# A fused four-block kernel on one Trainium2 core: gathers of 16 batches issued during the expert tiles, the second dense layer of the graph block one slot later, and a score row made by transposes

## The chip, the cores and the metric

The kernel runs on one core of a Trainium2 chip, in one launch. The metric is the device time of an execution in microseconds. The profile is of one execution of the same program; its engines are PE (matmul), DVE (vector), ACT (activation), POOL (GpSimd) and SP (which here only issues DMAs).

## What is computed

x has 64 batches of 128 tokens with 128 features. Four residual blocks follow each other, each on a layer-normed x. The third is the one that the change is about; the second hands it its input.

```python
x = x + L0_gnn(layernorm(x))     # graph attention with 8 heads
x = x + L0_ffn(layernorm(x))     # shared expert + 2 of 8 private experts per token
x = x + L1_gnn(layernorm(x))     # below
x = x + L1_ffn(layernorm(x))     # half of the tokens of each batch, by a rank
def gat(inp, adj, W, a):
    h = inp @ W
    f1, f2 = h @ a[:F, 0], h @ a[F:, 0]
    e = leaky_relu(f1[:, :, None] + f2[:, None, :], 0.2)
    if adj is not None: e = where(adj > 0, e, -9e15)
    return elu(softmax(e, axis=2) @ h)
def L1_gnn(x):
    out = relu(x @ mlp1_w + mlp1_b)                       # "dense 1", 256 wide
    out = elu(gat(relu(out), None, W_fc, a_fc)) + out     # first attention
    out = relu(out @ mlp2_w + mlp2_b)                     # "dense 2", 128 wide
    return relu(elu(gat(relu(out), adj, W_hand, a_hand)) + out)   # second attention
```

## The kernel before, in words

All is float32 unless said. The stages follow each other with a barrier between them: set-up and the first attention block (to about 281 us of the span), the experts (`experts_phase`, to 645), the combine with the graph block (`combine_graph_phase`, 648 to 982), the last FFN.

**Experts.** In the shared stage PE runs the shared expert over 16 groups of 4 batches, while DVE works out, for each token, its two experts and the row ("slot") that it gets in a table sorted by expert; POOL then scatters the normed tokens of each batch to these rows of `slot_rows_in` in HBM, 128 scatters in all (L1283). The rows are cut into 71 tiles of 256. A tile is loaded by SP, transposed, run through its expert's two layers, and stored by SP to `slot_rows_out`. The tiles are processed in the order of `needs`, the last of the eight chunks (of 8 batches) from which they hold rows, so that the first can start while later chunks are still scattered. `y_ok` counts the tiles whose result DVE has written. `xn_all` and `xnT_all` hold the normed tokens in SBUF, and from the tiles on the first 24 batches' places of `xnT_all` serve as tile buffers.

**Combine and graph.** A token's two expert results are gathered back by POOL, one gather of 128 rows for each batch and choice (`pool_gather`, L1548), into two buffers `y_slot` that live only in this phase. 16 groups of 4 batches run through a software pipeline. Its stages are n (combine with the weights and statistics), a (normalise, transpose, dense 1), b (first attention up to the scaled softmax), c (its product, ELU, residual, dense 2), d (second attention) and e (output). In slot g each engine does one stage of each of six groups: n of group g+4, a of g+3, b of g+2, c of g+1, d of g and e of g-1. Slots run from -4 to 16, and each engine works in the order in which `pe_slot`, `act_slot`, `dve_slot` and the POOL block write them; nothing is reordered, and engines meet only at semaphores. The group's steps that are spoken of later:

- combine (L1558) and normalisation (L1579) on DVE, the transposes (L1589) on PE.
- h1 (L1619): the projection of 4 batches, 256 columns of features and one of f1 scores. f2 (L1627): the row of f2 scores, broadcast to all partitions by two matmuls with a weight `w_f2_fc` that repeats one column 128 times. Score sum (L1641, ACT), leaky ReLU (L1648) and maximum on DVE, exp (L1656) on ACT, reciprocal (L1662) on DVE, scaling (L1667) on POOL, transposes (L1675) on PE.
- the product (L1690), ELU on ACT and DVE (last step: the maximum, L1713), the residual add into `u1` on POOL (L1718), dense 2 (L1725) into the PSUM tile `rr`, its ReLU on ACT (L1731).
- second attention: projection (L1739), and at its end transposes of dense 2's result, again into `rr` (L1802). Output: t2 (L1842), s2 (L1846), which reads `rr`, and the add to x (L1851), on DVE.

`rr` has one buffer, and so has `u1`: dense 2 of a group waits until s2 of the group two earlier has read `rr`, and the residual add of a group waits until dense 2 of the group before it has read `u1`:

```python
def pe_c_dense(pe, g):
    wait(pe, s["s2_ok"], g - 1)
    wait(pe, s["r2_ok"], g)
    wait(pe, s["u1_ok"], g + 1)
def pool_c_residual(pool, g, p):
    wait(pool, s["r2_ps"], g)
    wait(pool, s["t1_ok"], g + 1)
```

Of the kernel before, what the change touches and what calls it, by code (L numbers as in the profile page):

```python
# [8 lines left out]
I32 = mybir.dt.int32  # L9
# [247 lines left out]
def head_attention_phase(nc, k, a):  # L257
# [8 lines left out]
    with ExitStack() as ctx:  # L266
# [514 lines left out]
        with nc.Block() as block:  # L781
            @block.sync
            def _(sp):
# [57 lines left out]
def persistent(nc, ctx):  # L841
# [14 lines left out]
    k.w_f2_fc = sb("w_f2_fc", [P, 2, P])  # L856
# [24 lines left out]
    k.slots_zeroed = ctx.enter_context(nc.semaphore("slots_zeroed"))  # L881
    k.zero_dmas = 9
# [52 lines left out]
USED = 4096.0  # L935

# [11 lines left out]
def experts_phase(nc, k, a):  # L948

    with ExitStack() as ctx:  # L950
# [42 lines left out]
        pool_fence = sb("r_pool_fence", [P, CHUNKS])  # L993

# [25 lines left out]
        scattered = [sem(f"m_scattered{p}") for p in range(2)]  # L1020
        x_in = [sem(f"m_x_in{q}") for q in range(U)]
# [203 lines left out]
        with nc.Block() as block:  # L1225
# [29 lines left out]
            def _(pool):  # L1255
# [5 lines left out]
                pool.iota(j_end[:], [[0, 1]], base=TILE, channel_multiplier=TILE, allow_small_or_imprecise_dtypes=True)  # L1261
                pool.iota(tile_far[:], [[1, TILES]], base=-int(FAR), channel_multiplier=0,
# [25 lines left out]
                pool.memset(pool_fence[:, CHUNKS - 1:CHUNKS], 0.0).then_inc(s["arrived"], 1)  # L1288

# [49 lines left out]
            def _(dve):  # L1339
# [85 lines left out]
                dve.tensor_copy(payload[:, 0:EXPERTS, 2], needs[:])  # L1425
                fold(dve.scalar_tensor_tensor(marked[:], valid[:], -FAR, place[:], ALU.mult, ALU.add))
# [12 lines left out]
                dve.tensor_copy(k.tile_table[:, 0:TILES], counts[0:3, 184:184 + TILES])  # L1439
                dve.wait_ge(k.experts_loaded, 16 * k.expert_dmas)  # L1440
# [10 lines left out]
                dve.tensor_copy(k.w_f2_fc[:], fold_1[:, :, 1:2].to_broadcast([P, 2, P]))  # L1451
# [20 lines left out]
def combine_graph_phase(nc, k):  # L1472
# [10 lines left out]
    with ExitStack() as ctx:  # L1483
# [10 lines left out]
        y_slot = [sb(f"y{c}", [P, BATCHES, D]) for c in range(TOPK)]  # L1494
# [141 lines left out]
        def act_b_sum(act, g, p):  # L1636
# [97 lines left out]
        def pe_d_h2(pe, g, p):  # L1734
            wait(pe, s["h1_ok"], full(lambda n: n * GB, g, 1))
# [7 lines left out]
        def pe_d_f2(pe, g, p):  # L1743
            wait(pe, s["y1_ok"], full(lambda n: n, g, 1))
# [118 lines left out]
        def pe_slot(pe, g, half, p, on):  # L1863
# [450 lines left out]
```

## Time and profile before

| | us |
|---|---|
| median of 3 runs | 1118.62 |
| lowest, highest | 1110.05, 1119.38 |
| the profiled execution: its time | 1118.37 |
| its span, first to last instruction | 1116.7 |
| PE busy | 978.3 |
| DVE busy | 739.4 |
| ACT busy | 674.0 |
| POOL busy | 477.6 |

A busy time is a sum over all stages; which engine ends last in a stage is read from that stage's rows. The 1.7 us between the execution's time and its span lie around the program.

### The profile page before, as it was taken

What the parts mean: (1) busy time and instruction counts of PE and PEld (TensorE: products, weight loads), DVE (VectorE), ACT (ScalarE), POOL (GpSimd) and SP (SyncE); (2) the same over time, 40 slices, a digit from 0 to 9 for tenths busy, and PEclk for the clock granted to TensorE, in tenths of its full rate; (3) what the DMA queues carried; (4) which work ended last, traced back from release to release, by engine and by line L of the source; (5) the groups of instructions that cost most, each with busy time, mean ns of one, the idle gap of its engine ahead of it and who ended that gap; (6) DMA issues with size and microseconds to landing.
All of it is one profiled execution on the core that took longest, in us unless ns stands there. A gap on an engine that the chain in (4) does not pass through costs nothing. (4 is left out here: it accounts for less than half of the span.)

```text
span 1116.7 us, 25162 instructions
## 1 busy us (share of the span) xinstructions
PE 978.3 (88%) x7980; PEld 818.8 (73%) x7980; DVE 739.4 (66%) x2234; ACT 674.0 (60%) x1670; POOL 477.6 (43%) x474
## 2 busy tenths in 40 slices
PE   1788999998999999999999925899999998459998
PEld 1577888887577799999999913566666665349997
DVE  4688988885650145555555423588898895569998
ACT  4445666654433456666666612788888887467773
POOL 2554566651065554544300056677767712011111
PEclk9988999997899999999999966999999999679999
DMA  7901010111623137666665411011110100001111
GB/s 202 375 5 40 32 44 38 38 40 71 177 63 123 51 108 206 205 203 203 191 190 173 122 45 48 28 37 30 31 36 27 34 3 1 1 1 38 29 38 48
DMA packets 91705, 94.14 MB, mean 84 GB/s; under 512 B 16336, under 2 KB 69712, under 8 KB 90448
## 3 DMA queue, kind: packets, MB, share of 16 engines
q1 hardware_dynamic: 71936, 50.40, 14.4%
q10 hardware_dynamic: 11472, 25.63, 7.9%
q0 software_dynamic: 8192, 16.79, 4.9%
q8 instruction: 55, 0.90, 0.3%
q14 instruction: 50, 0.41, 0.1%
HBM read 52.54 MB, written 33.96 MB: 77 GB/s over the span
## 5 line engine op out<-in xcount | busy, mean ns | idle before, releaser
L1548 POOL DMA_INDIRECT g_y<-slot_rows_out,slots x128 | 128.7, 1005 | 143.5 <-SPq L1977 94.4
L1283 POOL DMA_INDIRECT slot_rows_in<-xn_all,slots x128 | 126.7, 990 | 135.5 <-DMA slot_rows_in<-xn_all,slots 92.4
L1170 ACT ACTIVATE s_hT<-s_hp,expert 128x256 f32<-128x256 f32 x284 | 111.2, 475 | 51.0 <-PE s_hp L1161 51.0
L1183 PE MATMUL s_yp<-w_experts,s_hT 128*128 x1136 | 138.0, 275 | 0.0
L1183 PEld LDWEIGHTS s_yp<-w_experts,s_hT 128*128 128x128 f32 x1136 | 132.8, 192 | 0.0
L1191 DVE TENSOR_TENSOR xnT_all<-s_yp,expert 128x256 f32<-128x256 f32 x71 | 30.1, 424 | 116.0 <-PE s_yp L1183 116.0
L489 DVE SCALAR_TENSOR_TENSOR l_mi<-l_sbc,mT 128x512 bf16<-128x512 f32 x128 | 84.3, 669 | 5.3 <-PE l_sbc L480 4.3
L1159 PE MATMUL s_hp<-e_xh,e_wh 128*128 128x256 f32 x284 | 86.0, 303 | 0.0
L1082 ACT ACTIVATE s_hT<-s_hp,b_shared 128x512 f32<-128x512 f32 x64 | 44.0, 687 | 65.7 <-PE s_hp L1065 64.2
L1161 PE MATMUL s_hp<-e_xh,e_wl 128*128 128x256 f32 x284 | 80.2, 282 | 0.0
L1160 PE MATMUL s_hp<-e_xl,e_wh 128*128 128x256 f32 x284 | 80.2, 282 | 0.0
L1141 ACT CAST e_wh<-expert 128x512 fp32r<-128x512 f32 x71 | 43.9, 619 | 44.0 <-issue 44.0
L1619 PE MATMUL g_hh<-w_fc,g_r1T 128*128 128x257 f32 x256 | 64.9, 400 | 4.0 <-ACT g_h L1634 3.1
L1718 POOL TENSOR_TENSOR g_u<-g_t,g_r1T 128x1024 f32<-128x1024 f32 x16 | 42.1, 2631 | 53.1 <-DVE g_t L1713 53.1
L2112 POOL TENSOR_TENSOR f_wd<-f_wb,ident 128x512 f32<-128x512 f32 x16 | 21.3, 1334 | 100.2 <-ACT f_wb L2106 100.2
L1073 PEld LDWEIGHTS s_yp<-w_shared,s_hT 128*128 128x128 f32 x512 | 59.5, 192 | 6.3 <-issue 6.2
L1065 PE MATMUL s_hp<-xnT_all,w_shared 128*128 128x512 f32 x128 | 60.4, 618 | 1.5 <-PEq L89 1.5
L1619 PEld LDWEIGHTS g_hh<-w_fc,g_r1T 128*128 128x128 f32 x256 | 48.5, 199 | 17.3 <-ACT g_h L1634 8.7
L1073 PE MATMUL s_yp<-w_shared,s_hT 128*128 128x128 f32 x512 | 60.0, 276 | 0.0
L2157 PE MATMUL f_yp<-w_last,f_hT 128*128 128x128 f32 x512 | 59.6, 275 | 0.0
L2157 PEld LDWEIGHTS f_yp<-w_last,f_hT 128*128 128x128 f32 x512 | 58.4, 192 | 0.1
L1558 DVE SCALAR_TENSOR_TENSOR x_tok<-g_y,weights,x_tok 128x128 f32<-128x128 f32 x128 | 47.2, 429 | 14.6 <-DMA g_y<-slot_rows_out,slots 14.4
(323 smaller groups left out, 2633.9 us busy)
## 6 DMA issues: line engine op xcount, KB each, us to landing
expert<-expert_rows ACTq DMA_DIRECT2D x65, 322.0 KB, 3.3
slot_rows_in<-zeros SPq DMA_DIRECT2D x9, 1024.0 KB, 12.5
xnT_all<-slot_rows_in SPq DMA_DIRECT2D x71, 128.0 KB, 3.6
slot_rows_out<-xnT_all SPq DMA_DIRECT2D x71, 128.0 KB, 2.4
xn_all<-l_xr SPq DMA_DIRECT2D x16, 256.0 KB, 2.3
xnT_all<-l_rT SPq DMA_DIRECT2D x16, 256.0 KB, 2.3
out_dram<-f_ot SPq DMA_DIRECT2D x16, 256.0 KB, 2.3
w_experts<-in_L_ffn_W2p_dram SPq DMA_DIRECT2D x8, 256.0 KB, 3.9
```

Source lines behind the costliest of these rows:

```text
L489: ins = dve.scalar_tensor_tensor(mi[:, b % 2, 4 * h:4 * h + 4, :], sbc[:, h, :].rearrange("p (q i) -> p q i", q=4), 0.0, k.mT[:].unsqueeze ...
L1065: pe.matmul(hp[:, c, :], k.w1_shared[:, c * P:(c + 1) * P], k.xnT[:, bass.ds(g * GB, GB), :], start=True, stop=True).then_inc(s["sh_ps"], 1)
L1073: ins = pe.matmul(yp[p][:, b * P:(b + 1) * P], s_hT[p][:, c, b * P:(b + 1) * P], k.w2_shared[:, c, :], start=(c == 0 and b == 0), stop=(c ...
L1159: pe.matmul(out_c, wh[q % 2][:, at], xh[q % 2][:], start=True, stop=False)
L1160: pe.matmul(out_c, wh[q % 2][:, at], xl[q % 2][:], start=False, stop=False)
L1161: pe.matmul(out_c, wl[q % 2][:, at], xh[q % 2][:], start=False, stop=True).then_inc(s["h_ps"], 1)
L1170: nc.scalar.activation(hT[q % 2][:, c, :], hp[:, c, 0:TILE], ACT.Gelu, bias=wt[q][:, F + c:F + c + 1]).then_inc(s["h_ok"], 1)
L1183: ins = pe.matmul(yp[q % 2][:, h * D:(h + 1) * D], hT[q % 2][:, c, h * P:(h + 1) * P], w2, start=(c == 0 and h == 0), stop=(c == FC - 1), ...
L1283: pool.indirect_dma_start(k.rows_in, bass.IndirectOffsetOnAxis(ap=k.slots[:, c, b:b + 1], axis=0), k.xn[:, b, :], None).then_inc(scattered ...
L1548: pool.indirect_dma_start(y_slot[c][:, b, :], None, k.rows_out, bass.IndirectOffsetOnAxis(ap=k.slots[:, c, b:b + 1], axis=0))\
L1619: ins = pe.matmul(hh[:, b % 2, 0:W1C], r1T[p][:, c, b * P:(b + 1) * P], k.w_fc[:, c, 0:W1C], start=(c == 0), stop=(c == H1 - 1))
L2157: ins = pe.matmul(yp[p][:, b * P:(b + 1) * P], hT[p][:, c, b * P:(b + 1) * P], k.w2_last[:, c, :], start=(c == 0 and b == 0), stop=(c == F ...
```

## The change

1. **Early gathers.** Once its scatters are done, POOL gathers the results of the first two chunks, 16 batches or four groups, during the tiles. DVE works out for each of the two chunks the last tile that holds one of its rows; POOL loads that number and waits until `y_ok` shows that the tile's store is through. The gathered rows go to `xn_all` and, 24 batches further on, to `xnT_all`, which now live through the graph phase; `y_slot` is gone. `slot_rows_out` is filled with zeros during the first attention block, by nine DMAs between SP's own stores. In the graph phase POOL gathers groups 4 to 15 only.
2. **Dense 2 in the following slot.** A new stage r (dense 2 and its ReLU) stands between c and d. In slot g: n of group g+5, a of g+4, b of g+3, c of g+2, r of g+1, d of g, e of g-1; slots run from -5 to 16. On PE dense 2 stands before f2, on DVE the output's t2 and s2 before the ELU maximum of c, on ACT dense 2's ReLU before the copy of the second attention's transposes.
3. **f2 by transposes.** h1 has a column more (258), which holds f2 as a column. Four PE transposes of that column, broadcast to 128 columns, write the row that two matmuls wrote before. `w_f2_fc` is gone.

```diff
                 for g in range(GROUPS):
                     sp_keep(sp, g)
+                    if g < k.zero_dmas:
+                        some = rows[:, 2048 * g:min(2048 * g + 2048, rows.shape[1])]
+                        sp.dma_start(some, k.zeros[:, 0:some.shape[1]]).then_inc(k.out_zeroed, 16)
+                sp.wait_ge(k.out_zeroed, 16 * k.zero_dmas)
...
+GATHERED_EARLY = 2
+def slot_rows(k, c, b):
+    return k.xn[:, b, :] if c == 0 else k.xnT[:, (b + 2 * AHEAD * TILE // P) % BATCHES, :]
...
+                pool.wait_ge(s["table"], 1)
+                for n in range(TOPK * CHUNK * EC):
+                    b, c = n // TOPK, n % TOPK
+                    if n % (TOPK * CHUNK) == 0:
+                        at = b // CHUNK
+                        stored = pool.value_load(last_at[at:at + 1, 0:1], min_val=1 + U, max_val=TILES + U)
+                        pool.wait_ge(s["y_ok"], stored)
+                        pool.tensor_tensor(gather_fence[:, at:at + 1], k.ones[:, 0:1], k.ones[:, 0:1], ALU.mult)
+                    wait(pool, early[c], 16 * b)
+                    if n % IN_A_ROW == 0:
+                        wait(pool, early[1 - c], 16 * b)
+                    pool.indirect_dma_start(
+                        slot_rows(k, c, b), None, k.rows_out,
+                        bass.IndirectOffsetOnAxis(ap=k.slots[:, c, b:b + 1], axis=0)).then_inc(early[c], 16)
...
+                fold(dve.tensor_scalar(after_place[:], place[:], float(1 + U), None, ALU.add))
+                fold(dve.scalar_tensor_tensor(holds[:], counts[here, 128:128 + EC * EXPERTS]
+                                              .rearrange("p (c e) -> p c e", e=EXPERTS), j_start[here],
+                                              after_place[:].unsqueeze(1).to_broadcast([J, EC, EXPERTS]),
+                                              ALU.is_gt, ALU.mult))
+                dve.tensor_reduce(last_of[:], holds[:], AX.X, ALU.max)
...
+                for q in range(U):
+                    dve.wait_ge(out[q], 16 * len(range(q, TILES, U)))
+                dve.memset(store_fence[:], 0.0).then_inc(s["y_ok"], U)
...
         def pe_b_f2(pe, g, p):
             wait(pe, s["y1_ok"], g)
-            wait(pe, s["y2_ok"], g - 1)
-            for c in range(H1):
-                ins = pe.matmul(ff[:], k.w_f2_fc[:, c, :], r1T[p][:, c, :], start=(c == 0), stop=(c == H1 - 1))
+            wait(pe, s["y2_ok"], g - 2)
+            for b in range(GB):
+                wait(pe, s["h1_ok"], g * GB + b + 1)
+                ins = pe.transpose(ff[:, b * P:(b + 1) * P], h1[p][:, b, FD + 1:FD + 2].to_broadcast([P, P]), k.ident[:])
             ins.then_inc(s["f1_ps"], 1)
...
+            if on["r"]:
+                pe_c_dense(pe, g + 1)
             if on["b"]:
-                pe_b_f2(pe, g + 2, p)
+                pe_b_f2(pe, g + 3, q)
...
-                pool_gather(pool, 0, range(8))
-                for g in range(-4, GROUPS):
+                pool_gather(pool, FIRST, range(8))
+                for g in range(-3, GROUPS):
                     on = stages(g)
-                    more = g + 5 < GROUPS
+                    more = -2 <= g < GROUPS - FIRST - 3
```

On PE, a regular slot of the graph phase before, from the second attention's projection (g_hh from g_r2T) on. g_tb from g_xn are the transposes of the normed group, g_ff from g_r1T is f2, g_rr from g_u1 is dense 2:

```order
L1739 MATMUL g_hh<-w_hand,g_r2T1 128x129 x4
L1746 MATMUL g_ff<-g_r2T1,w_f2_hand 128x512
L1690 MATMUL g_mm<-g_p1T,g_h10 128x128 x8
L1619 MATMUL g_hh<-w_fc,g_r1T1 128x257 x8
L1589 MATMUL g_tb<-ident,g_xn 128x128 x4
L1627 MATMUL g_ff<-g_r1T1,w_f2_fc 128x512 x2
L1790 MATMUL g_tb<-ident,g_p2 128x128 x4
L1602 MATMUL g_mm<-g_xT,w_mlp1 128x512 x2
L1725 MATMUL g_rr<-g_u1,w_mlp2 128x512 x2
L1810 MATMUL g_av<-g_h2,g_p2T 128x128 x4
L1802 MATMUL g_rr<-ident,g_r2T1 128x128 x4
L1675 MATMUL g_tb<-ident,g_pn1 128x128 x4
```

The same slot on PE in the changed kernel:

```order
L1787 MATMUL g_hh<-w_hand,g_r2T1 128x129 x4
L1794 MATMUL g_ff<-g_r2T1,w_f2_hand 128x512
L1738 MATMUL g_mm<-g_p1T,g_h11 128x128 x8
L1666 MATMUL g_hh<-w_fc,g_r1T0 128x258 x8
L1636 MATMUL g_tb<-ident,g_xn 128x128 x4
L1773 MATMUL g_rr<-g_u1,w_mlp2 128x512 x2
L1675 MATMUL g_ff<-ident,g_h10 128x128 x4
L1838 MATMUL g_tb<-ident,g_p2 128x128 x4
L1649 MATMUL g_mm<-g_xT,w_mlp1 128x512 x2
L1858 MATMUL g_av<-g_h2,g_p2T 128x128 x4
L1850 MATMUL g_rr<-ident,g_r2T1 128x128 x4
L1723 MATMUL g_tb<-ident,g_pn1 128x128 x4
```

Dense 2 has moved from behind dense 1 (g_mm from g_xT) to ahead of f2, and f2 is four transposes.

On DVE, the same slot before, from the first cut of c's ELU (g_v1) to the first attention's maximum; g_xn is the normalisation, g_t1 is the ELU maximum of c, g_t2 and g_s2 belong to the output, g_e1 is leaky:

```order
L1703 TENSOR_SCALAR g_v1<-g_v1 128x1024
L1579 TENSOR_SCALAR g_xn<-x_tok,g_mv1,g_rstd1 128x128 x4
L1713 SCALAR_TENSOR_TENSOR g_t1<-g_w1,g_mm 128x1024
L1842 SCALAR_TENSOR_TENSOR g_t2<-g_w2,g_q2 128x512
L1846 TENSOR_TENSOR g_s2<-g_t2,g_rr 128x512
L1648 SCALAR_TENSOR_TENSOR g_e1<-g_sum1 128x512
L1650 TENSOR_REDUCE g_nmax1<-g_e1 128x4
```

And in the changed kernel:

```order
L1751 TENSOR_SCALAR g_v1<-g_v1 128x1024
L1626 TENSOR_SCALAR g_xn<-x_tok,g_mv1,g_rstd1 128x128 x4
L1890 SCALAR_TENSOR_TENSOR g_t2<-g_w2,g_q2 128x512
L1894 TENSOR_TENSOR g_s2<-g_t2,g_rr 128x512
L1761 SCALAR_TENSOR_TENSOR g_t1<-g_w1,g_mm 128x1024
L1696 SCALAR_TENSOR_TENSOR g_e1<-g_sum1 128x512
L1698 TENSOR_REDUCE g_nmax1<-g_e1 128x4
```

t2 and s2 have changed places with the ELU maximum.

On POOL, the graph phase of the changed kernel begins with eight gathers, and then comes the first scaling (g_pn1); before, 32 gathers stood ahead of it. The last gathers of the eight, and what follows:

```order
L1595 DMA xn_all<-slot_rows_out,slots 128x128
L1595 DMA xnT_all<-slot_rows_out,slots 128x128
L1715 TENSOR_TENSOR g_pn1<-g_p1,g_rden1 128x512
L1595 DMA xn_all<-slot_rows_out,slots 128x128
L1595 DMA xnT_all<-slot_rows_out,slots 128x128
L1595 DMA xn_all<-slot_rows_out,slots 128x128
L1595 DMA xnT_all<-slot_rows_out,slots 128x128
L1595 DMA xn_all<-slot_rows_out,slots 128x128
L1595 DMA xnT_all<-slot_rows_out,slots 128x128
L1766 TENSOR_TENSOR g_u1<-g_t1,g_r1T0 128x1024
```

Six gathers, the residual add (g_u1), two gathers and a scaling then repeat, as before the change.

## Rows read from the trace of the kernel before

**Rows 1.** The page: span, then busy us (share of span) xinstructions.

```profile
span 1116.7 us, 25162 instructions
...
PE 978.3 (88%) x7980; PEld 818.8 (73%) x7980; DVE 739.4 (66%) x2234; ACT 674.0 (60%) x1670; POOL 477.6 (43%) x474
```

**Rows 2.** Stretches: from:to, us, busy us by engine, PE clock, DMA share, GB/s.

```profile
450.00:500.00 50.00, 50.00 (x439) 50.00 (x438) 26.13 (x59) 31.68 (x73) 25.61 (x27) 1.00 0.70 204
550.00:600.00 50.00, 50.00 (x439) 50.00 (x438) 26.43 (x60) 32.05 (x74) 2.01 (x3) 1.00 0.63 179
650.00:675.00 25.00, 8.91 (x17) 4.71 (x18) 8.93 (x44) 3.41 (x9) 17.39 (x19) 0.50 0.17 50
...
950.00:1000.00 50.00, 23.68 (x85) 17.18 (x86) 27.78 (x77) 24.88 (x59) 5.88 (x4) 0.66 0.00 1
```

**Rows 3.** Timeline, graph phase's start: start us, us, engine, line, operation [idle before].

```profile
648.40 0.97 POOL L1548 DMA_INDIRECT g_y<-slot_rows_out,slots  x1 [94.35 <-SPq L1977]
...
650.07 0.23 DVE L1985 TENSOR_TENSOR weights<-weights 128x64 f32<-128x64 f32 x1
...
659.16 2.38 DVE L1558 SCALAR_TENSOR_TENSOR x_tok<-g_y,weights,x_tok 128x128 f32<-128x128 f32 x8 [8.86 <-DMA g_y<-slot_rows_out,slots]
...
683.86 0.18 DVE L1662 RECIPROCAL g_rden<-g_den 128x4 f32<-128x4 f32 x1 [0.67 <-ACT g_p L1656]
...
691.67 1.05 POOL L1667 TENSOR_TENSOR g_pn<-g_p,g_rden 128x512 f32<-128x512 f32 x1
```

**Rows 4.** Timeline: leaky of group 3.

```profile
738.90 0.80 DVE L1648 SCALAR_TENSOR_TENSOR g_e<-g_sum 128x512 f32<-128x512 f32 x1 [1.17 <-ACT g_sum L1641]
```

**Rows 5.** Timeline: a regular slot without gathers, around leaky of group 13.

```profile
902.04 1.11 DVE L1579 TENSOR_SCALAR g_xn<-x_tok,g_mv,g_rstd 128x128 f32<-128x128 f32 x4
...
903.37 0.60 PE L1589 MATMUL g_tb<-ident,g_xn 128*128 128x128 f32 x4
...
903.80 1.88 PE L1627 MATMUL g_ff<-g_r1T,w_f_fc 128*128 128x512 f32 x4
...
904.61 0.68 DVE L1842 SCALAR_TENSOR_TENSOR g_t<-g_w,g_q 128x512 f32<-128x512 f32 x1
...
904.84 2.67 POOL L1718 TENSOR_TENSOR g_u<-g_t,g_r1T 128x1024 f32<-128x1024 f32 x1 [9.59 <-DVE g_t L1713]
...
905.43 0.69 DVE L1846 TENSOR_TENSOR g_s<-g_t,g_rr 128x512 f32<-128x512 f32 x1
...
906.03 1.12 ACT L1641 ACTIVATE g_sum<-g_ff,g_h 128x128 f32<-128x128 f32 x4
...
907.25 0.80 DVE L1648 SCALAR_TENSOR_TENSOR g_e<-g_sum 128x512 f32<-128x512 f32 x1 [1.13 <-ACT g_sum L1641]
...
908.46 1.88 PE L1725 MATMUL g_rr<-g_u,w_mlp 128*128 128x512 f32 x4
...
918.70 1.11 DVE L1579 TENSOR_SCALAR g_xn<-x_tok,g_mv,g_rstd 128x128 f32<-128x128 f32 x4
```

**Rows 6.** Timeline: POOL's residual add and leaky of group 15.

```profile
938.29 2.67 POOL L1718 TENSOR_TENSOR g_u<-g_t,g_r1T 128x1024 f32<-128x1024 f32 x1 [9.46 <-DVE g_t L1713]
...
940.02 1.49 DVE L1648 SCALAR_TENSOR_TENSOR g_e<-g_sum 128x512 f32<-128x512 f32 x1 [0.45 <-ACT g_sum L1641]
```

**Rows 7.** Timeline: the last two projections of the second attention; next phase's start.

```profile
945.98 1.06 PE L1739 MATMUL g_hh<-w_hand,g_r2T 128*128 128x129 f32 x8
...
963.23 1.06 PE L1739 MATMUL g_hh<-w_hand,g_r2T 128*128 128x129 f32 x8
...
982.21 0.55 DVE L2244 CAST f_w1h<-w_last 128x512 fp32r<-128x512 f32 x1 [0.32 <-PEq L1977]
```

**Rows 8.** Scatters: the page's group (busy, mean ns, idle before), and POOL's closing fence.

```profile
L1283 POOL DMA_INDIRECT slot_rows_in<-xn_all,slots x128 | 126.7, 990 | 135.5 <-DMA slot_rows_in<-xn_all,slots 92.4
...
553.95 0.10 POOL L1288 MEMSET r_pool_fence<- 128x1 f32 x1 [1.38 <-DMA slot_rows_in<-xn_all,slots]
```

**Rows 9.** The page, DMA issues: count, KB each, us to landing.

```profile
slot_rows_in<-zeros SPq DMA_DIRECT2D x9, 1024.0 KB, 12.5
```

More of the change, by code:

```diff
@@ L1020, in experts_phase @@
         scattered = [sem(f"m_scattered{p}") for p in range(2)]
+        early = [sem(f"m_early{c}") for c in range(TOPK)]
         x_in = [sem(f"m_x_in{q}") for q in range(U)]
@@ L1288, in _ @@
                 pool.memset(pool_fence[:, CHUNKS - 1:CHUNKS], 0.0).then_inc(s["arrived"], 1)
+                pool.wait_ge(s["table"], 1)
[12 more added lines that the diff above has]
+                        bass.IndirectOffsetOnAxis(ap=k.slots[:, c, b:b + 1], axis=0)).then_inc(early[c], 16)
+                for c in range(TOPK):
+                    pool.wait_ge(early[c], 16 * CHUNK * EC)
             @block.scalar
@@ L1493, in combine_graph_phase @@
         G4 = [P, GB, P]
-        y_slot = [sb(f"y{c}", [P, BATCHES, D]) for c in range(TOPK)]
+        FIRST = GATHERED_EARLY * CHUNK // GB
         st, fence, lnv = sb("st", [P, GB, 6]), sb("fence", [P, 1]), sb("lnv", [P, GB])
@@ L1540, in pool_gather @@
         def pool_gather(pool, g, which):
+            later = g - FIRST
             for n in which:
@@ L1734, in pe_d_h2 @@
         def pe_d_h2(pe, g, p):
-            wait(pe, s["h1_ok"], full(lambda n: n * GB, g, 1))
+            wait(pe, s["h1_ok"], full(lambda n: n * GB, g, 2))
             wait(pe, s["h2_ok"], g)
@@ L1743, in pe_d_f2 @@
         def pe_d_f2(pe, g, p):
-            wait(pe, s["y1_ok"], full(lambda n: n, g, 1))
+            wait(pe, s["y1_ok"], full(lambda n: n, g, 2))
             wait(pe, s["y2_ok"], g)
@@ L1885, in pe_slot, with act_slot @@
             if on["b"]:
-                pe_b_transpose(pe, g + 2)
-        def act_slot(act, g, half, p, on):
+                pe_b_transpose(pe, g + 3)
+        def act_slot(act, g, p, on):
             q = 1 - p
@@ L1896, in act_slot @@
             if on["a"]:
[L1897 removed]
+                act_n_rstd(act, g + 4, p)
             if on["e"]:
@@ L1962, in runs @@
                 return 0 <= group < GROUPS
-            return dict(n=runs(g + 4), a=runs(g + 3), b=runs(g + 2), c=runs(g + 1), d=runs(g), e=runs(g - 1))
+            return dict(n=runs(g + 5), a=runs(g + 4), b=runs(g + 3), c=runs(g + 2), r=runs(g + 1), d=runs(g),
+                        e=runs(g - 1))
         def slots(slot, eng):
-            everything = dict(n=True, a=True, b=True, c=True, d=True, e=True)
-            first, last = 2, GROUPS - 4
-            for g in range(-4, first):
-                slot(eng, g, g // 2, g % 2, stages(g))
-            for i in range(first // 2, last // 2):
-                for p in range(2):
-                    slot(eng, i * 2 + p, i, p, everything)
-            for g in range(last, GROUPS + 1):
-                slot(eng, g, g // 2, g % 2, stages(g))
+            for g in range(-5, GROUPS + 1):
+                slot(eng, g, g % 2, stages(g))
         with nc.Block() as block:
```

109 lines of the change are left out of this document (57 added, 52 removed).

## The prediction, made before the changed kernel was run

> **What bounds the kernel now.** I read the page first: a span of 1116.7 us with PE busy in 88% of it [rows 1], so no engine is the limit everywhere and the limit has to be found stage by stage. The table by stretches came next. In the routed tiles PE is busy 50 of 50 us, and it is the same 439 matmuls with POOL's scatters beside them (450 to 500) as without (550 to 600) [rows 2]. At the start of the combine-and-graph phase, 650 to 675, PE is busy 8.9 of 25 us at half clock, and 950 to 1000, where that phase drains and the last one starts, is thin again [rows 2]. So there are three things to look at: the fill of the graph phase, its regular slots, its drain. The reader names a slot best by the leaky ReLU of the first attention (L1648, "leaky" below): one per group of four batches.
>
> Fill: the phase starts with POOL's first gather at 648.40; the weights are ready at 650.30, but the first combine runs only at 659.16, when eight gathers have landed [rows 3]. The reciprocal of group 0's first softmax is done at 684.04, and then POOL, which still has 32 gathers in its queue, takes the scaling only at 691.67: another 7.6 us [rows 3].
>
> Slots: from leaky 3 (738.90) to leaky 13 (907.25) ten slots take 168.35, 16.83 each [rows 4, 5]. What closes this loop is not PE. In the slot at 907.25, DVE works without a wait from leaky to the end of the normalisation (L1579) at 918.70 + 1.11 = 919.81: 12.56 us. From that normalisation's end (902.04 + 1.11 = 903.15) over the transpose on PE, the copy, the exp of the second attention and the score sum (906.03 to 907.15) on ACT back to leaky at 907.25 it is 4.10 [rows 5]. 12.56 + 4.10 = 16.66, the measured slot. The f2 matmuls (903.80 to 905.68) end before the score sum starts at 906.03, and so are not in the loop.
>
> Drain: leaky 15 starts at 940.02, the next phase at 982.21: 42.2 us [rows 6, 7].
>
> **The change part by part.**
>
> *Early gathers.* The scatters end at 553.95 [rows 8], the tiles just before 648.40. A scatter costs at most (126.7 + 135.5) / 128 = 2.05 us in POOL's queue [rows 8]; a gather in the graph phase (691.67 - 648.40) / 32 = 1.35 [rows 3]. The 32 early gathers therefore take 43 to 66 us and end between 597 and 620 if the tiles that they wait for are stored by 554. Tiles are sorted by the last chunk that they need, so the last one with a row of the first two of eight chunks should be in the first half; I take no wait. The tiles lose nothing: their PE was full with the scatters too [rows 2]. Ahead of this, nine more 1 MB stores of zeros enter SP's queue, one behind each group's two stores; the nine such stores of the kernel before landed in 12.5 us each, all in flight together [rows 9]. Nothing waits for the new ones before the stage's end, and nothing in them can gain: 0, and at the upper end one landing that nothing hides, 12.5. The planning adds some five tiny DVE instructions and one PE transpose in the shared stage, which has PE, not DVE, as its limit: 0.
>
> *Fill.* The first combine needs no gather and starts at 650.3, 8.9 earlier. The f2 row of four transposes ends some 1.2 sooner than four passes of 1.88 together, so the reciprocal of group 0 comes near 674.0. POOL has by then only 8 gathers behind it (648.40 + 8 x 1.35 = 659.2), so the scaling follows at once, 17.6 earlier. PE then has no long idle and no half clock as in 650 to 675 [rows 2]; I take 3 us more for that. Leaky 3 would be at 738.90 - 20 = 719. Bounds: -9 (the start alone) to -24.
>
> *Slots.* Two parts act. The f2 edit takes 1.88 us off PE (L1627) and adds four transposes, 0.60 by the four of L1589 [rows 5]; as f2 was not in the loop, that is worth 0 by itself. The second dense layer (L1725, "dense 2") moves on PE from behind d's transpose to ahead of f2, for a group one slot older. It writes the PSUM tile rr, and waits until the residual add s2 (L1846) of this slot's oldest group has read it. Before, dense 2 came late enough (908.46, s2 ended 906.12) [rows 5]. Now f2, the score sum and so leaky queue behind it, and the loop is: leaky, 12.56 on DVE to the end of the normalisation; t2 and s2 (904.61 to 906.12: 1.51); dense 2, whose four passes start 0.43 apart (1.72); the transposes (0.60); the score sum (1.12); and about 0.3 for four hand-overs (one is seen: 907.15 to 907.25) [rows 5]. That is 17.8, 1.1 above the slot now. DVE's ELU maximum (L1713), put behind s2 by the change, fills part of the wait and costs nothing.
>
> A second cost follows. POOL's residual add (L1718) of the slot must now wait for dense 2 of the same slot, as both use one u1: it starts 2.1 after s2's end (1.88 and two hand-overs) and, 2.35 long when it starts undisturbed (an estimate: 2.67 in the row [rows 5], less the 0.3 for which DVE's t2 ran into it), ends at 4.45, while leaky is due at 3.7. The row at 940.02 shows what then happens: leaky took 1.49 and ended 0.55 behind the residual's end at 940.96 [rows 6]. So leaky ends at 5.0 instead of 4.5, 0.5 more than the 0.80 it takes now. 17.8 + 0.5 = 18.3, and 0.1 for slots with gathers: 18.4.
> The Trainium skill, SBUF — State Buffer, section "Who interferes with whom", says that a DVE instruction with two SBUF inputs and a GpSimd instruction that reads SBUF exclude each other, and that the later one waits for all of the first. The trace agrees: leaky ended 0.55 after the residual, while s2, which reads one input from PSUM, ran in 0.69 in the middle of one [rows 5]. By the rule the full 0.69 would follow the residual's end, and the slot would be 18.5.
>
> Ten slots at 18.4; for group 4, whose predecessor lacks the output stage's statistics, 16.9; for group 15, without a combine, 17.3: 218.2 against 201.1 now (738.90 to 940.02): +17. Bounds: the old loop is still in the code, so a slot cannot fall below 16.66: -1; a residual wholly ahead of leaky and slow gathers, 19.3: +26.
>
> *Drain.* Group 15's second dense layer comes one slot later. Now the projections of the second attention (L1739) of the last two groups start at 945.98 and 963.23, and 19.0 us follow the later one [rows 7]. Then there are three such slots left. In one without the first attention the chain is, by the durations of the regular slot, 1.9 (h2, f2), about 2.0 ACT, 2.1 DVE, 1.5 t2 and s2, 1.9 dense 2, 1.3 ACT, 2.0 sums and transposes: 12.7; the next has some 2 more from the half clock after idle. The first comes some 5.5 after leaky 15 (6.0 now). 5.5 + 12.7 + 14.8 = 33 to the last L1739 instead of 23.2: +9 to +10; I take +9, bounds +4 and +13.
>
> *Sum.* -20 + 17 + 9 = +6 on the profiled execution's 1118.37, which is within 0.3 of the median: 1124. No measurement of this kernel tells less than about 1% (11 us) from no change.
>
> **The rivals.**
> 1. *The wait for s2 does not close the loop* (DVE's run shortens, or a hand-over I add is hidden), and slots stay at 16.8. For it: 12.56 is the time of DVE instructions that partly run beside POOL's, and these shift. Against it: dense 2 stands on PE ahead of f2 without exception. -20 + 0 + 9 = -11: 1107.
> 2. *POOL's last two gathers delay the scaling.* They stand between residual and scaling. With the residual's end as zero, the scaling is due at 3.5 and two gathers end at 2.9; from 1.6 us a gather they decide, then the transpose of the attention, and all of the next slot, are late. At 2 us a gather it costs 0.8 in some nine slots, +7, and the fill gives less: 1132.
> 3. *The early gathers do not fit:* a tile with early rows is stored late, POOL is still gathering when the tiles end, and the phase starts 10 to 20 us later. For it: rare experts' tiles span many chunks. Against it: 28 us of room. 1118 + 6 + 12 = 1136.
>
> **How the numbers follow.** Forecast 0.50, rival 1 0.24, rival 2 0.17, rival 3 0.09. Faster by over 1% (under 1107): half of rival 1, and some of the forecast with a larger fill: 0.18. Slower by over 1% (above 1129.6): most of rivals 2 and 3, and the forecast's upper end with 18.9 us slots: 0.28. The rest, 0.54, is within 1%. The range: 1106 (rival 1) to 1137 (rival 3).
>
> **What would show it.** Right: the first combine near 650, the first scaling near 674, leaky 3 near 719; PE waiting for DVE's s2 before dense 2 by 0.5 to 1.5 us in every regular slot; leaky longer than 1 us, inside the residual's end; slots at 18.4; three L1739 groups after leaky 15. Wrong: slots at or under 16.8; POOL gathering past 645; a scaling in mid-phase that waits for gathers; a PE that is not waiting before dense 2.

## The result and the profile after

The changed kernel takes 1135.55 us (median of 10 runs, 1129.32 to 1141.88), the kernel before 1116.53 in the same set. The ratio is 1.0182, with a 95% interval of 1.0146 to 1.0218: slower by 19 us. The forecast was 1124 with a range of 1106 to 1137: the signs of the sum and of its three terms were right, but the time came 11.5 us above the forecast, the difference between the kernels 13 us above its +6, and the outcome held likeliest, a change within 1%, did not come. Executions of one kernel fall into a faster and a slower group: all ratios are of the faster ones, and the stages of e4 are left out of the table below because its profiled execution was of the slower.

The page of the profile after, against [rows 1]: PE is a little less busy in a longer span, and the row of the granted clock (40 slices, of 28.5 us here) shows 8s at 684 to 741 and, in the regular slots, at 769 to 798, where the row of before, shown below it, has only 9s from its 698 us to the drain.

```profile
span 1139.4 us, 25192 instructions
...
PE 974.6 (86%) x7981; PEld 825.2 (72%) x7981; DVE 746.0 (65%) x2239; ACT 677.0 (59%) x1670; POOL 473.3 (42%) x477
...
PEclk9879998997899999999999968898999999769999
```

```profile
PEclk9988999997899999999999966999999999679999
```

The stretches, with the columns of [rows 2]. Tiles: again 439 matmuls in 50 us, although POOL now gathers beside them. The graph phase's start has lost part of its idle time; 750 to 800, in the middle of the regular slots, has a clock of 0.93.

```profile
450.00:500.00 50.00, 50.00 (x439) 50.00 (x438) 26.02 (x59) 32.07 (x74) 23.78 (x26) 1.00 0.69 209
550.00:600.00 50.00, 50.00 (x439) 50.00 (x439) 25.59 (x58) 31.93 (x74) 20.76 (x24) 1.00 0.72 207
650.00:675.00 25.00, 11.48 (x36) 6.46 (x36) 12.26 (x53) 7.75 (x19) 7.71 (x8) 0.73 0.10 28
750.00:800.00 50.00, 40.87 (x207) 30.44 (x208) 41.33 (x132) 37.20 (x103) 30.18 (x27) 0.93 0.11 31
```

*The early gathers and the start.* The timeline of POOL: the closing fence of the scatters (against [rows 8]), the wait for the stored tile, the first and the last early gather; then the graph phase's first gather, first combine, first reciprocal and first scaling (against [rows 3]).

```profile
559.11 0.10 POOL L1307 MEMSET r_pool_fence<- 128x1 f32 x1 [1.38 <-DMA slot_rows_in<-xn_all,slots]
559.98 0.23 POOL L1316 TENSOR_TENSOR r_gather_fence<-ones 128x1 f32<-128x1 f32 x1 [0.78 <-DVE xnT_all L1209]
560.72 1.00 POOL L1320 DMA_INDIRECT xn_all<-slot_rows_out,slots  x1 [0.50 <-issue]
...
626.88 0.94 POOL L1320 DMA_INDIRECT xnT_all<-slot_rows_out,slots  x1 [0.30 <-issue]
...
653.66 0.94 POOL L1595 DMA_INDIRECT xn_all<-slot_rows_out,slots  x1 [25.84 <-SPq L2018]
...
655.66 1.14 DVE L1605 SCALAR_TENSOR_TENSOR x_tok<-xn_all,weights,x_tok 128x128 f32<-128x128 f32 x4
...
676.46 0.18 DVE L1710 RECIPROCAL g_rden<-g_den 128x4 f32<-128x4 f32 x1 [0.67 <-ACT g_p L1704]
676.72 1.05 POOL L1715 TENSOR_TENSOR g_pn<-g_p,g_rden 128x512 f32<-128x512 f32 x1 [12.49 <-DVE g_rden L1710]
```

The wait for the stored tile is 0.78 at most. The gathers take 67.1 us together (560.72 to 627.82) and leave POOL idle for 25.84 before the phase. From the phase's first gather the first scaling comes after 23.1 us instead of 43.3.

*A slot.* The timeline around leaky of group 7. Dense 2 (L1773) waits for s2 (L1894), f2 (L1675) stands behind it, and leaky (L1696) waits for both and then shares 0.64 us with POOL's residual (L1766). The transposes of the first attention (L1723) wait 2.54 for POOL's scaling, where the kernel before shows 0.17 to 0.26 in its regular slots (one is in the row by itself) and the version e10 below 0.26, and the matmuls behind them run slow: 1.55 and 1.92 for what takes 1.06 and 1.02 at full clock.

```profile
789.37 0.63 PE L1723 MATMUL g_tb<-ident,g_pn 128*128 128x128 f32 x4 [2.54 <-POOL g_pn L1715]
789.83 1.55 PE L1787 MATMUL g_hh<-w_hand,g_r2T 128*128 128x129 f32 x8
791.17 1.92 PE L1794 MATMUL g_ff<-g_r2T,w_f_hand 128*128 128x512 f32 x2
...
798.95 0.69 DVE L1894 TENSOR_TENSOR g_s<-g_t,g_rr 128x512 f32<-128x512 f32 x1
...
799.69 1.98 PE L1773 MATMUL g_rr<-g_u,w_mlp 128*128 128x512 f32 x4 [0.56 <-DVE g_s L1894]
...
801.51 0.60 PE L1675 MATMUL g_ff<-ident,g_h 128*128 128x128 f32 x4
...
801.76 2.35 POOL L1766 TENSOR_TENSOR g_u<-g_t,g_r1T 128x1024 f32<-128x1024 f32 x1 [4.45 <-PE g_rr L1773]
...
803.47 1.19 DVE L1696 SCALAR_TENSOR_TENSOR g_e<-g_sum 128x512 f32<-128x512 f32 x1 [2.71 <-ACT g_sum L1689]
```

```profile
861.79 0.63 PE L1675 MATMUL g_tb<-ident,g_pn 128*128 128x128 f32 x4 [0.23 <-POOL g_pn L1667]
```

Two neighbouring slots as stretches, from leaky to leaky: the same instructions, 18.2 us at a clock of 1.00 and 19.4 at 0.91. Of the eleven slots from 728.0 to 936.1, five are of the first kind (18.1 to 18.5), six of the second (19.1 to 19.6); the means are 18.3 and 19.4.

```profile
803.50:821.70 18.20, 14.43 (x79) 10.39 (x78) 15.12 (x47) 14.05 (x42) 11.32 (x11) 1.00 0.11 31
821.70:841.10 19.40, 15.96 (x79) 11.61 (x79) 15.25 (x48) 14.33 (x42) 11.79 (x11) 0.91 0.10 28
```

*The drain*, against [rows 6, 7]: leaky 15 starts at 953.46 (1.18 long), and three more groups of the second projection follow instead of two.

```profile
959.10 1.06 PE L1787 MATMUL g_hh<-w_hand,g_r2T 128*128 128x129 f32 x8
...
972.61 1.06 PE L1787 MATMUL g_hh<-w_hand,g_r2T 128*128 128x129 f32 x8
...
986.49 1.06 PE L1787 MATMUL g_hh<-w_hand,g_r2T 128*128 128x129 f32 x8
...
1005.47 0.55 DVE L2285 CAST f_w1h<-w_last 128x512 fp32r<-128x512 f32 x1 [0.32 <-PEq L2018]
```

*Where the time is*, by the same marks in both traces (first gather, leaky 3, leaky 15, last group of the second projection, next phase). Start of the phase: 653.66 against 648.40, +5.3. Fill to leaky 3: 74.4 against 90.5, -16.1. Twelve slots: 225.4 against 201.1, +24.3. Leaky 15 to the last group: 33.0 against 23.2, +9.8. From there to the next phase: 19.0 in both. The +5.3 cannot be put down to the change: every kernel below gathers early too, and their profiled executions start the phase between 639.0 and 654.7, on both sides of the 648.4 of before. Without it the sum is -16.1 + 24.3 + 9.8 = +18.0, and the medians differ by 19.0.

### The profile page after: what moved, and what is told of

Read it like the earlier page. It is cut to its first block and busy times, and to the rows that moved or that the text cites. A ratio compares the mean times of both kernels' runs of the same rounds, so it can differ in the third digit from the quotient of the medians.

```text
span 1139.4 us, 25192 instructions
## 1 busy us (share of the span) xinstructions
PE 974.6 (86%) x7981; PEld 825.2 (72%) x7981; DVE 746.0 (65%) x2239; ACT 677.0 (59%) x1670; POOL 473.3 (42%) x477
## 5 line engine op out<-in xcount | busy, mean ns | idle before, releaser
L1766 POOL TENSOR_TENSOR g_u<-g_t,g_r1T 128x1024 f32<-128x1024 f32 x16 | 37.6, 2352 | 97.0 <-PE g_rr L1773 95.8
L1595 POOL DMA_INDIRECT xn_all<-slot_rows_out,slots x48 | 51.1, 1064 | 45.2 <-SPq L2018 25.8
L1666 PE MATMUL g_hh<-w_fc,g_r1T 128*128 128x258 f32 x256 | 61.7, 388 | 1.9 <-ACT g_h L1682 1.0
L539 POOL TENSOR_TENSOR l_hn<-l_heads,l_rden 128x128 f32<-128x128 f32 x64 | 25.7, 402 | 76.6 <-DVE l_rden L532 76.4
```

The source lines that it names most:

```text
L1595: pool.indirect_dma_start(slot_rows(k, c, b), None, k.rows_out, bass.IndirectOffsetOnAxis(ap=k.slots[:, c, b:b + 1], axis=0))\
L1666: ins = pe.matmul(hh[:, b % 2, 0:W1C], r1T[p][:, c, b * P:(b + 1) * P], k.w_fc[:, c, 0:W1C], start=(c == 0), stop=(c == H1 - 1))
```

## The experiments

The theory: the wait for s2, which the change puts ahead of f2 and so ahead of leaky, sets the slots; leaky beside the residual adds some; the later slot of dense 2 lengthens the drain; the early gathers alone would give some 20 us. The rivals: the early gathers or the zero stores cost something of their own; POOL, held up behind dense 2, sets the slots; PE's lost clock does. The stages below are read from the profiled execution of each: first gather to leaky 3, leaky 3 to leaky 15 (12 slots), leaky 15 to the start of the last matmul of the second projection (the eighth of its last group, 0.8 behind the first). Ratios are to the kernel before in runs on the same chip.

| kernel | ratio (95%) | fill | 12 slots | drain |
|---|---|---|---|---|
| before | 1 | 90.5 | 201.1 | 24.0 |
| changed | 1.0182 (1.0146 to 1.0218) | 74.4 | 225.4 | 33.8 |
| e1 old pipeline | 0.9785 (0.9656 to 0.9914) | 69.6 | 200.4 | 24.9 |
| e10 the same again | 0.9817 (0.9766 to 0.9868) | 70.4 | 201.6 | 24.0 |
| e7 early gathers alone | 0.9818 (0.9675 to 0.9960) | 70.5 | 200.5 | 24.0 |
| e2 two u1 | 1.0073 (1.0023 to 1.0123) | 74.2 | 215.2 | 34.3 |
| e3 dense 2 behind f2 | 1.0319 (1.0236 to 1.0403) | 73.1 | 238.8 | 39.3 |
| e4 both | 1.0051 (1.0004 to 1.0099) | - | - | - |
| e5 both, maximum first | 1.0053 (1.0002 to 1.0104) | 74.4 | 206.7 | 39.8 |
| e6 eight extra matmuls | 1.0223 (1.0079 to 1.0366) | 73.9 | 224.2 | 36.3 |
| e9 five extra matmuls | 1.0104 (1.0052 to 1.0155) | 73.4 | 218.4 | 34.9 |
| e8 f2 by matmuls | 1.0267 (1.0103 to 1.0431) | 77.7 | 236.3 | 35.2 |

**e1, e10, e7: which part is it?** e1 and e10 take the second part out of the changed kernel:

```diff
-            if on["r"]:
-                pe_c_dense(pe, g + 1)
             if on["b"]:
-                pe_b_f2(pe, g + 3, q)
+                pe_b_f2(pe, g + 2, p)
...
+            if on["c"]:
+                pe_c_dense(pe, g + 1)
```

(and the same shift on the other engines, in the waits' counts and in POOL's list). e7 has f2 by matmuls as well, so that of the change only the early gathers are left.

> The changed kernel with the group pipeline of before (dense 2 in its old slot and its old place on PE, six stages), keeping the early gathers and the f2 transposes. Theory (the wait for s2 ahead of f2 makes the slots longer, and the later slot of dense 2 makes the drain longer): slots 16.8 us as in before, drain 42 as in before, only the fill's gain of 16 to 20 left: about 1098 to 1101. Rival (the f2 transposes or the early gathers themselves make the slots longer): slots above 18, 1125 or more. Rival (the nine zero stores cost 5 us ahead of the tiles): 1104 to 1106, with the first gather of the graph phase 5 us later than in before.

> e1 once more, in more rounds, as the version that the runs point to: slots 16.8, 1098, some 1.7% faster than before and 3.4% faster than the changed kernel. Rival (e1's four runs fell low by chance): 1105 or more.

> The kernel before with the early gathers alone: f2 by matmuls of a replicated weight, the group pipeline of before. Theory (f2 is not in the loop of the old pipeline): as e1, 1098, slots 16.8; the fill may be 1 us longer. Rival (the f2 edit gave part of e1's gain): 1104 or more.

All three came out at 0.979 to 0.982, some 20 us faster than before, with the slots and the drain of before. So the early gathers give what the forecast put on them, zero stores and planning cost nothing that shows, and the f2 edit is worth nothing in the old pipeline. All that the changed kernel loses, 0.9817 to 1.0182 or some 41 us, comes with the second part, the later slot of dense 2 and the new orders on PE, DVE and ACT that go with it. A slot of e10, where leaky waits 1.13 for the score sum instead of 2.71 and the transposes wait 0.26; PE's longest wait there is the 1.88 ahead of the second attention's transposes:

```profile
844.10 0.63 PE L1838 MATMUL g_tb<-ident,g_p 128*128 128x128 f32 x4 [1.88 <-ACT g_p L1824]
...
845.07 0.86 DVE L1696 SCALAR_TENSOR_TENSOR g_e<-g_sum 128x512 f32<-128x512 f32 x1 [1.09 <-ACT g_sum L1689]
846.28 1.88 PE L1773 MATMUL g_rr<-g_u,w_mlp 128*128 128x512 f32 x4
...
849.93 0.63 PE L1723 MATMUL g_tb<-ident,g_pn 128*128 128x128 f32 x4 [0.26 <-POOL g_pn L1715]
...
858.35 0.60 PE L1675 MATMUL g_ff<-ident,g_h 128*128 128x128 f32 x4
...
861.79 0.81 DVE L1696 SCALAR_TENSOR_TENSOR g_e<-g_sum 128x512 f32<-128x512 f32 x1 [1.13 <-ACT g_sum L1689]
```

Dense 2 (846.28) fills the time between the first dense layer and the second attention's sums there. e10 is the version that the runs point to, ahead of both kernels.

**e2: the residual beside leaky.**

```diff
-        v1, w1, t1, u1 = (sb(n, [P, H1, GB * P]) for n in ("v1", "w1", "t1", "u1"))
+        v1, w1, t1 = (sb(n, [P, H1, GB * P]) for n in ("v1", "w1", "t1"))
+        u1 = [sb(f"u1{p}", [P, H1, GB * P]) for p in range(2)]
...
-            wait(pool, s["r2_ps"], g)
+            wait(pool, s["r2_ps"], g - 1)
```

> The changed kernel with two u1 buffers, so that POOL's residual no longer waits for dense 2 of the same slot. Theory: the wait for s2 stays on the loop and only the 0.4 to 0.5 us goes that leaky loses beside the residual: leaky 0.8 instead of 1.2, slots 18.4 instead of 18.9, about 1130. Rival (POOL behind dense 2, by the residual or by the gathers and the scaling that queue behind it, is what lengthens the slots): slots 17 or less, about 1112. Rival (no part of it is on the path): 1135.

The mechanism of the theory held, and the gain was twice what it had put on it. The timeline of e2: the residual now starts beside dense 2 and ends at 885.22, just ahead of leaky, which takes 0.69 instead of 1.19, while dense 2 still waits for s2 and leaky still 2.71.

```profile
867.72 0.69 DVE L1697 SCALAR_TENSOR_TENSOR g_e<-g_sum 128x512 f32<-128x512 f32 x1 [2.71 <-ACT g_sum L1690]
...
880.91 0.69 DVE L1895 TENSOR_TENSOR g_s<-g_t,g_rr 128x512 f32<-128x512 f32 x1
...
881.65 1.98 PE L1774 MATMUL g_rr<-g_u,w_mlp 128*128 128x512 f32 x4 [0.65 <-DVE g_s L1895]
...
882.87 2.35 POOL L1767 TENSOR_TENSOR g_u<-g_t,g_r1T 128x1024 f32<-128x1024 f32 x1 [10.59 <-DVE g_t L1762]
...
885.43 0.69 DVE L1697 SCALAR_TENSOR_TENSOR g_e<-g_sum 128x512 f32<-128x512 f32 x1 [2.71 <-ACT g_sum L1690]
```

This slot is 885.43 - 867.72 = 17.71, at full clock: the loop that the forecast summed to 17.8 without the residual. The residual cost 18.2 - 17.7 = 0.5 a slot, as forecast, some 6 us in twelve slots. The twelve fell by 10.2: PE's wait ahead of the transposes is 2.04 there instead of 2.54, and three of the eleven slots up to leaky 14 run at a clock of 0.91 instead of six.

**e3 and e4: f2 ahead of dense 2.** e3 swaps the two on PE, e4 does it with e2's two u1.

```diff
-            if on["r"]:
-                pe_c_dense(pe, g + 1)
             if on["b"]:
                 pe_b_f2(pe, g + 3, q)
+            if on["r"]:
+                pe_c_dense(pe, g + 1)
```

> The changed kernel with dense 2 put behind f2 on PE instead of ahead of it, still in the later slot and with one u1. Theory: f2, the score sum and leaky no longer wait for s2, slots fall towards 16.7; POOL's residual still waits for dense 2, now a little later against leaky, so that in slots with gathers the last two gathers push the scaling by up to 2 us: slots 16.8 to 18, 1111 to 1124. Rival (the lost clock of PE or POOL is what lengthens the slots): 18.5 or more, 1131 or more.

> Both edits together: dense 2 behind f2, and two u1. Theory: neither leaky nor the scaling waits for dense 2, slots as in before, 16.8, and the granted clock back near 1.00; the longer drain (+9) and the shorter fill (-16) stay: about 1110. Rival (PE's lost clock has a reason of its own, such as f2 as transposes or the h2 ahead of it): slots 17.5 or more with a clock under 0.97, 1119 or more.

Both expectations failed. e3 is the slowest of all, 19.9 a slot, which is on the side of its rival, though f2 (903.74) no longer waits. The gate has only moved: one u1 still makes the residual wait for dense 2, the residual starts 0.8 ahead of leaky (1.7 in the changed kernel), and leaky, which shares more of its time with it, takes 2.10.

```profile
903.58 0.69 DVE L1894 TENSOR_TENSOR g_s<-g_t,g_rr 128x512 f32<-128x512 f32 x1
...
903.74 0.60 PE L1675 MATMUL g_ff<-ident,g_h 128*128 128x128 f32 x4
...
904.32 1.98 PE L1773 MATMUL g_rr<-g_u,w_mlp 128*128 128x512 f32 x4
...
906.38 2.35 POOL L1766 TENSOR_TENSOR g_u<-g_t,g_r1T 128x1024 f32<-128x1024 f32 x1 [13.58 <-PE g_rr L1773]
907.19 2.10 DVE L1696 SCALAR_TENSOR_TENSOR g_e<-g_sum 128x512 f32<-128x512 f32 x1 [1.79 <-ACT g_sum L1689]
```

Leaky ends 0.56 after the residual (909.29 and 908.73), and 5.02 after s2's end (904.27). In the slot of the changed kernel shown above s2 ends at 799.64 and leaky at 804.66, also 5.02: in these two kernels the order on PE does not matter, as leaky cannot run beside the residual. What e3 loses on top is clock: its transposes wait 57.6 us for the scaling over 16 groups, 46.2 in the changed kernel, and 700 to 900 runs at 0.80 to 0.93. The Trainium skill, SBUF — State Buffer, section "Who interferes with whom", says that a DVE instruction with two SBUF inputs contends with a GpSimd one that reads SBUF, and calls the port pair that they share an exclusive lock; that the later one waits for the whole of the first, as the prediction had it, it says in so many words only of other DVE modes. The trace agrees but for 0.13 us, as 0.56 and not the full 0.69 of leaky follow the residual's end.

e4 is better, but its slots at full clock are still 17.4, with a leaky of 1.50 (872.03 to 873.53) that again ends 0.55 after a residual (870.62 to 872.98).

```profile
870.62 2.36 POOL L1767 TENSOR_TENSOR g_u<-g_t,g_r1T 128x1024 f32<-128x1024 f32 x1 [2.10 <-DVE g_t L1762]
...
872.03 1.50 DVE L1697 SCALAR_TENSOR_TENSOR g_e<-g_sum 128x512 f32<-128x512 f32 x1 [1.55 <-ACT g_sum L1690]
```

In e4 that residual waits for the ELU maximum (L1762 there), which the change had put behind s2; it starts 1.4 ahead of leaky, where in the kernel before it starts 2.4 ahead of it [rows 5]. The numbers of e4 are those of its rival, but not for the rival's reason: PE still waits 2.6 for the scaling, and seven of the eleven slots run at 0.91, while e10, with f2 by transposes as well, loses its clock in one.

**e5: the maximum back ahead of t2 and s2.**

```diff
-            if on["e"]:
-                dve_e_out(dve, g - 1)
             if on["c"]:
                 dve_c_max(dve, g + 2)
+            if on["e"]:
+                dve_e_out(dve, g - 1)
```

> As e4 (dense 2 behind f2, two u1, still one slot later), and on DVE the ELU maximum back ahead of t2 and s2, as in before. The trace of e4 has a residual that starts late, because the maximum that it waits for stands behind s2, and leaky next to it takes 1.50 instead of 0.80. Theory: with the maximum first the loop is that of before, slots of 16.8 at full clock; the fill gains the 20 us that e1 gained, the drain stays 10 longer: 1117 - 20 + 10 = 1107, or some 1110 where PE's clock still falls in some slots. Rival (the residual beside leaky is not what makes e4's slots 17.4 at full clock): 1122 or more.

The mechanism held, the time did not; the fill gave 16.1, not 20. Leaky is 0.80 again and the slots are 17.2, the shortest of any version with the later dense 2, but not 16.8: two ACT operations that stand ahead of the first softmax's exp (r2's ReLU and the copy of p2T) now come late behind dense 2, and DVE waits 0.50 for the exp before the reciprocal. And the drain grew to 39.8: with the maximum first, s2 of the last groups queues on DVE behind a maximum that waits for ACT, and dense 2 on PE behind s2, for 6.48 us (3.91 in the changed kernel). Dense 2 then takes 3.78 (2.82 there, and 1.98 at full clock). That slot of the drain is 3.5 us longer than in the changed kernel, 17.0 against 13.5; the other 2.5 come ahead of it, and no run took them apart.

```profile
947.45 1.22 DVE L1762 SCALAR_TENSOR_TENSOR g_t<-g_w,g_mm 128x1024 f32<-128x1024 f32 x1 [1.34 <-ACT g_w L1757]
948.59 0.68 DVE L1891 SCALAR_TENSOR_TENSOR g_t<-g_w,g_q 128x512 f32<-128x512 f32 x1
949.40 0.69 DVE L1895 TENSOR_TENSOR g_s<-g_t,g_rr 128x512 f32<-128x512 f32 x1
...
950.15 3.78 PE L1774 MATMUL g_rr<-g_u,w_mlp 128*128 128x512 f32 x4 [6.48 <-DVE g_s L1895]
```

So the later slot of dense 2 is not saved by freeing leaky of it: it has no fewer waits in a slot than the old place, and one slot more.

**e6 and e9: PE's clock.** Extra matmuls that nothing reads, in PE's wait ahead of the transposes (eight in e6, five in e9):

```diff
+            if on["d"] and on["b"]:
+                for _ in range(5):
+                    pe.matmul(hh[:, 0, 260:510], k.w_f2_hand[:], r2T[p][:, 0:250], start=True, stop=True)
             if on["b"]:
                 pe_b_transpose(pe, g + 3)
```

> The changed kernel with eight more matmuls of 250 columns that nothing reads, in the 2.54 us in which PE waits for POOL's scaling ahead of the transposes of the first attention (about 1.9 us of work). Theory: the slots of 19.1 to 19.7 us are those in which PE's granted clock fell to half after this wait; with PE kept busy there all slots take 18.2 and the granted clock of 700 to 950 is 1.00: 8 us less, about 1127. Rival (the clock falls for another reason, or a low clock there costs nothing): 1135; where the matmuls run into the transposes: 1140 or more.

> As e6 with five extra matmuls instead of eight. In e6 one of them ran as two passes, all eight took 3.54 us instead of the 1.9 that I had put in, and the transposes behind them started 0.83 after the scaling's end instead of 0.15: every slot 18.75 at a granted clock of 1.00, none of 19.1 to 19.7 any more. Five take 2.2, inside the wait of 2.54. Theory: clock 1.00 from 750 to 950 and every slot 18.1 to 18.3, 6 to 8 us less than the changed kernel: 1128 to 1130. Rival (a slot at full clock is 18.7 for another reason): 1135.

e6 alone settles little: the clock stayed at 1.00 from 750 to 900, but the extra work, twice as long as meant, held up the transposes, and every slot took 18.7. In e9 it fits, the wait that is left is 0.42 (the first row below), the clock is 1.00 from 750 to 950, and the slots are all of the short kind:

```profile
832.26 0.63 PE L1723 MATMUL g_tb<-ident,g_pn 128*128 128x128 f32 x4 [0.42 <-POOL g_pn L1715]
```

```profile
808.80:827.10 18.30, 16.64 (x89) 12.20 (x88) 15.17 (x48) 14.17 (x42) 12.19 (x11) 1.00 0.11 30
827.10:845.30 18.20, 16.55 (x89) 12.20 (x88) 15.11 (x47) 14.09 (x42) 11.28 (x11) 1.00 0.11 31
845.30:863.60 18.30, 16.64 (x89) 12.20 (x89) 15.15 (x47) 14.18 (x42) 11.43 (x11) 1.00 0.10 30
```

The twelve slots fall by 225.4 - 218.4 = 7.0 us and the ratio from 1.0182 to 1.0104, 0.8% or 8.7 us. The intervals of the two ratios overlap a little (from 1.0146 to 1.0155), but the granted clock over the span tells the two apart in every execution: 0.935 to 0.946 in twelve of the changed kernel, 0.951 to 0.956 in six of e9. More work on PE made the kernel faster, as the theory had it.

**e8: f2 in the new loop.** The changed kernel with the two full matmuls of before for f2:

```diff
-            for b in range(GB):
-                wait(pe, s["h1_ok"], g * GB + b + 1)
-                ins = pe.transpose(ff[:, b * P:(b + 1) * P], h1[p][:, b, FD + 1:FD + 2].to_broadcast([P, P]), k.ident[:])
+            for c in range(H1):
+                ins = pe.matmul(ff[:], k.w_f2_fc[:, c, :], r1T[p][:, c, :], start=(c == 0), stop=(c == H1 - 1))
```

> The changed kernel with f2 by the two full matmuls of before (1.88) in place of the four transposes (0.60). Theory (f2 stands between dense 2 and leaky, in the loop that the wait for s2 closes): 1.28 more in each of 12 slots, some 15 us: 1150, slots 19.5 at full clock. Rival (f2 is hidden there too): 1135.

Between the two, nearer to the theory: 0.85% or 9.5 us over the changed kernel, though the intervals of the two ratios overlap; the twelve slots grew by 10.8, and leaky's wait for the score sum from 2.71 to 3.99, which is the 1.28 of f2:

```profile
838.70 0.69 DVE L1697 SCALAR_TENSOR_TENSOR g_e<-g_sum 128x512 f32<-128x512 f32 x1 [3.99 <-ACT g_sum L1690]
```

Not all of the 15 came, because leaky, later now, starts behind the residual and takes 0.69 instead of 1.19. The same edit is worth 0 in the old pipeline (e7 and e10) and some 10 us in the new one.

## Why the prediction was right or wrong

*Early gathers: right.* They take 2.10 us each (67.1 / 32), just above the upper of the two prices, wait 0.78 at most for a tile and leave the tiles alone. The nine stores of zeros and the planning, put at nothing, show nothing in e1, e7 or e10. Rival 3 (they do not fit) falls: POOL was done 26 us ahead of the phase.

*Fill: right by itself, the sum lost 4 of it.* In e10 leaky 3 comes after 70.4 us instead of 90.5: -20.1, the forecast's -20. The first combine came 2.0 after the phase's start (forecast 1.9) and the first scaling 23.1 after it (forecast 25.6). In the changed kernel leaky 1 is still 21.7 earlier than before (36.1 against 57.8 from the first gather), and leaky 3 only 16.1: the two slots between them take 19.1 each at a clock of 0.82, against 16.3 at 1.00 before, and the forecast had counted the slots' loss from leaky 3 on only.

*Slots: the mechanism right, the size too small.* This is the step that failed. Dense 2 waits for s2 in every regular slot (0.42 to 0.70), f2, the score sum and leaky behind it; the loop without the residual is 17.71 (e2; forecast 17.8), the residual adds 0.5 (forecast 0.5), and the slots at full clock are 18.1 to 18.5 (forecast 18.4). But the term was worked out as if PE kept its full clock. It did not in six of eleven slots, since dense 2, taken from where it stood, left PE waiting 2.5 us ahead of the transposes, and those slots took 19.1 to 19.6. So the twelve cost +24.3 and not +17; e9 shows 7.0 of that to be the clock. With the clock held, its twelve slots take 218.4, and the forecast had summed 218.2, a sum in which two small errors cancel: the slot of group 4 takes 18.1, not 16.9, and the ten behind it 18.3 on average, not 18.4. The forecast priced a low clock in the fill and in the drain, where rows showed one, and none in the slots, where the kernel before had none to show; it had looked for what waits for dense 2 in its new place, and not for what its old place had filled. The price of a low clock stood in no slot of before, but the gap could have been worked out: with dense 2 in its old place PE waits 0.26 ahead of the transposes, and taking 1.88 us away ahead of that wait and holding leaky up by 0.5 makes it some 2.6; 2.54 was measured, and 2.04 in e2, where leaky is not held up.

*The f2 edit: right as put, worth 0 by itself.* In the new loop it is worth some 10 us (e8), which the forecast had inside its 17.8.

*The ELU maximum, put at nothing: right while leaky waits for dense 2 anyway.* With that wait gone (e4), its later place costs 0.7 of leaky a slot.

*Drain: right.* 33.0 to the last group, forecast 33, and 19.0 behind it. Its three steps are 5.6, 13.5 and 13.9 (forecast 5.5, 12.7 and 14.8), so that the exact total is in part luck.

*The rivals.* Rival 1 (the wait does not close the loop) falls by every slot of the trace. Rival 2 (POOL's last two gathers delay the scaling) falls too: a gather takes 0.94 to 1.24 there, the two end 2.7 after the residual, and the scaling waits 0.69 for DVE's reciprocal when they are done. The forecast's own upper end (slots of 18.9, 1130 and more) was the nearest to what came in mechanism. By the number alone rivals 2 and 3 (1132 and 1136) were nearer than the forecast, and the range reaches as far as 1137 by rival 3's price: that it takes in 1135.55 is luck, as nothing of rival 3 happened.

*The sum.* Forecast -20 + 17 + 9 = +6; measured in the profiled executions -16.1 + 24.3 + 9.8 = +18.0, and +19.0 between the medians.

## What to carry to other kernels

When an instruction is moved up in an in-order queue, look at both places: in the new one at what now queues behind its wait, in the old one at the gap that it filled. A gap on PE can cost twice, as a wait and as clock for the work behind it, so ask of every move how long PE's longest wait in the loop becomes; e9 shows that matmuls which compute nothing can pay there (7 us in twelve slots). And measure the parts of a change apart: here one part was worth 20 us, another cost 41, and a third was worth nothing or 10 depending on the second.

## What the runs showed of the hardware that was not expected

PE waited the same 2.54 us in slots that kept the full clock and in slots that lost it: the slot that begins at 803.47 has its transposes start at 808.67 after a wait of 2.54 and runs at 1.00, the one before it, with the rows shown above, at 0.91.

```profile
808.67 0.63 PE L1723 MATMUL g_tb<-ident,g_pn 128*128 128x128 f32 x4 [2.54 <-POOL g_pn L1715]
```

Of the eleven slots from leaky 3 to leaky 14 of each kernel, those with a mean clock below 0.95 were, by PE's longest usual wait in a slot: none at 0.59 (before) and 0.70 (e9), one at 1.8 (e5, the slot with a single wait of 2.00) and one at 1.88 (e10), three at 2.04 (e2) but seven at 2.04 in e8, six at 2.54 (changed), all eleven at 3.4 (e3). So the loss grew with the wait, but the wait does not settle it alone, and whether a given slot is hit could not be told from the traces; that it costs some 1.1 us a slot in the changed kernel could.

One matmul of 250 fp32 columns stands in the trace as two instructions that start some 0.2 us apart (eight of them as 16 in 3.54 us), which the expectation of e6 had missed.
